# Adding the two expert results of each token in PSUM instead of on VectorE and GpSimd

**Trace summary.** How to read it: one execution, slowest core, us unless ns; L and a number is a source line. 1 busy time by engine, 2 the same in 40 slices (tenths; PEclk the granted TensorE clock), 3 DMA queues, 4 the chain that set the end, 5 groups by cost and what they waited for, 6 DMA issues and landing times.

```text
span 256.7 us, 5302 instructions
## 1 busy us (share of the span) xinstructions
PE 199.0 (78%) x1744; PEld 165.9 (65%) x1744; DVE 170.9 (67%) x524; ACT 119.3 (46%) x255; POOL 145.4 (57%) x150
## 2 busy tenths in 40 slices
PE   0389999999999899594954673936999999898052
PEld 0235979998999798554641521405999999897021
DVE  2979856381259342977877878531899999898054
ACT  2474076123300540538478370703788888786000
POOL 3059999599999330002777777100266767667350
PEclk9999999999999999998567575965899999999655
DMA  6900014260011011180111113226787876781283
GB/s 165 350 6 0 3 26 160 82 244 5 0 41 43 1 33 43 33 298 0 52 53 52 52 52 93 67 88 212 234 287 231 270 256 217 259 282 55 78 323 123
DMA packets 21258, 31.25 MB, mean 122 GB/s; under 512 B 3432, under 2 KB 10864, under 8 KB 21104
## 3 DMA queue, kind: packets, MB, share of 16 engines
q1 hardware_dynamic: 18096, 24.12, 28.2%
q0 software_dynamic: 2272, 4.69, 5.5%
q10 hardware_dynamic: 864, 2.10, 2.3%
HBM read 13.92 MB, written 6.73 MB: 80 GB/s over the span
## 4 chain that ended last, share of the span: by engine, by line
PE 22%; DVE 21%; POOL 17%; SPq 12%; DMA 11%; issue 9%; ACT 6%; ACTq 0%; DVEq 0%; POOLq 0%
POOL ar_t L332 15%; PE ps L1070 11%; SPq L391 6%; SPq L386 3%; DMA bandf<-in_band 3%; DMA rank_rows<-ar_t,xs 3%; PE ps L1023 2%; DMA ar_qf<-rank_rows 2%; DVE ar_t L982 2%; DMA xs<-expert_rows 2%; ACT ar_t L601 2%; PE ps L1237 2%; SPq L379 2%; DVE ar_t L995 2%; PE ps L1097 2%
## 5 line engine op out<-in xcount | busy, mean ns | idle before, releaser
L332 POOL TENSOR_TENSOR ar_t<-bandf,pwt 128x640 f32<-128x640 f32 (+1 forms) x56 | 60.3, 1119 | 13.0 <-DVE ar_ln L714 13.0
L473 POOL DMA_INDIRECT rank_rows<-ar_t,xs x39 | 38.9, 996 | 40.0 <-DVE ar_t L995 39.4
L1070 PEld LDWEIGHTS ps<-ar_x,ar_t 128*128 128x128 f32 x480 | 54.4, 190 | 1.7 <-issue 1.3
L1070 PE MATMUL ps<-ar_x,ar_t 128*128 128x128 f32 (+2 forms) x480 | 55.2, 274 | 0.2
L468 POOL DMA_INDIRECT expert_rows<-ar_t,rt x32 | 31.6, 987 | 35.5 <-DVE ar_t L911 27.0
L1023 PE MATMUL ps<-ar_ln 128*128 128x128 f16 x468 | 34.2, 226 | 0.0
L1288 PE MATMUL ps<-w2p,ar_t 128*128 x156 | 32.8, 276 | 0.9 <-DVE ar_t L995 0.9
L1023 PEld LDWEIGHTS ps<-ar_ln 128*128 128x128 f16 x468 | 29.6, 102 | 0.0
L984 DVE SCALAR_TENSOR_TENSOR ar_t<-ar_t 128x512 f16<-128x512 f32 x39 | 27.0, 692 | 1.3
L738 DVE STREAM_TRANSPOSE ar_ln<-ps 128x512 f32<-128x512 f32 x12 | 8.5, 712 | 29.0 <-PE ps L1070 28.8
L490 ACT ACTIVATE ar_t<-ps 128x512 f32<-128x512 f32 x39 | 23.3, 598 | 7.6 <-PE ps L1023 3.0
(11 more groups left out here) (147 smaller groups left out, 341.7 us busy)
## 6 DMA issues: line engine op xcount, KB each, us to landing
ar_ln<-w1p SPq DMA_DIRECT2D x39, 256.0 KB
xs<-expert_rows SPq DMA_DIRECT2D x39, 65.0 KB, 3.4
wst<-in_w SPq DMA_DIRECT2D x8, 256.0 KB, 3.6
ar_ln<-in_w SPq DMA_DIRECT2D x4, 512.0 KB, 5.9
bandf<-in_band SPq DMA_DIRECT2D x3, 640.0 KB, 7.4
ar_ln<-in_x_tok SPq DMA_DIRECT2D x4, 256.0 KB, 4.0
ar_u<-in_x_ch ACTq DMA_DIRECT2D x1, 1024.0 KB, 4.9
ar_qf<-rank_rows SPq DMA_DIRECT2D x4, 256.0 KB, 4.5
```

What stands on the lines that cost most here:

```text
L332: ins = engine.tensor_tensor(out[:, o, g0:g1], band, w.unsqueeze(2).unsqueeze(3).broadcast_to(shape), ALU.mult)
L473: pool.indirect_dma_start(back_d, bass.IndirectOffsetOnAxis(ap=xs[t % XS][:, C + 1:C + 2].bitcast(U32), axis=0), yy[u], None).then_inc(s_y ...
L1070: ins = mm_(out[:, :, y0:y1], th[h % 2][:, at:at + P], xpv[ty][:, :, g, y0 + dy:y1 + dy], start=dy == 2, stop=dy == 1)
```

**Starting point.**

| what | value |
|---|---|
| median of 3 runs | 257.77 us (256.92 to 259.02) |
| time of the profiled execution | 258.47 us |
| its span | 256.7 us |
| mean granted TensorE clock | 0.881 of full |
| PE, DVE, ACT, POOL busy | 78%, 67%, 46%, 57% of the span |
| chain that ended last, DMA `ar_qf<-rank_rows` | 2% of the span |

**Reference program.**

```python
top_w, top_idx = jax.lax.top_k(probs, K)                     # K = 2
h = jax.nn.gelu(jnp.einsum('bsh,ehf->bsef', x, w1) + b1, approximate=False)
expert_out = jnp.einsum('bsef,efh->bseh', h, w2) + b2
sel = jnp.take_along_axis(expert_out, top_idx[..., None], axis=2)
out = jnp.einsum('bskh,bsk->bsh', sel, top_w)
...
t = t + _L0_ffn_ref(_ln_t(t), ...)
x = _from_tokens(t, x)                                       # back to channels
```

**Patch.** The additions of VectorE and GpSimd and their semaphores go. TensorE waits for a quarter's two loads itself, and for each block of 128 tokens makes two products with the identity, one for each half, that accumulate in the same place of PSUM. A product with the block as the stationary side and the identity as the moving side gives the transposed block, as the transpose did.

```diff
-        s_ysum = [sem("y_summed_by_vector"), sem("y_summed_by_pool")]
...
-        def sum_ranks(engine, c):
-
-            a = slice(c * PN, (c + 1) * PN)
-            return engine.tensor_tensor(yb[0][:, a], yb[0][:, a], yb[1][:, a], ALU.add)
...
-            for c in range(1, PC, 2):
-                pool.wait_ge(s_yb[c * CH // PC], 16 * K)
-                sum_ranks(nc.gpsimd, c).then_inc(s_ysum[1], 1)
...
-            for c in range(0, PC, 2):
-                dve.wait_ge(s_yb[c * CH // PC], 16 * K)
-                sum_ranks(v, c).then_inc(s_ysum[0], 1)
-                if c:
-                    result(c - 2)
-                    result(c - 1)
-            result(PC - 2)
-            result(PC - 1)
+            for c in range(PC):
+                result(c)
...
             for c in range(PC):
-                pe.wait_ge(s_ysum[c % 2], c // 2 + 1)
+                pe.wait_ge(s_yb[c * CH // PC], 16 * K)
                 for i in range(PN // P):
                     a = c * PN + i * P
-                    ins = nc.tensor.transpose(ps[c][:, i * P:(i + 1) * P], yb[0][:, a:a + P], ident)
+                    for r in range(K):
+                        ins = mm_(ps[c][:, i * P:(i + 1) * P], yb[r][:, a:a + P], ident, start=r == 0, stop=r == K - 1)
                 ins.then_inc(s_yt, 1)
```

**After the run.** The edit cost 0.73% of the run time.

The changed kernel takes 260.11 us, the median of 20 runs (258.12 to 262.48), against 258.07 us for the kernel before in 20 runs beside it: a ratio of 1.0073, 95% interval 1.0048 to 1.0098. Timed once more beside the kernel before, the ratio was 1.0034 (1.0012 to 1.0057). By the two ratios the change costs 0.9 to 1.9 us; a gain of 0.2 us was forecast.

What follows compares the result with a forecast made beforehand. Only the tail changes and TensorE becomes its limit; with the clock back near 251 VectorE ends level with before, somewhat earlier gains a microsecond, together about 0.2 us less: 257.5 us, between 256.1 and 259.2.

Steps and rivals of the forecast that it cites:

- a product costs what a transpose costs: Tail, TensorE: 32 products replace 16 transposes, 16 more instructions, each about 0.25 us in the tail, 0.14 at full clock.
- The clock: Tail, TensorE: gapless work brings full clock back near 251, so the last quarter costs 1.1 us, VectorE ends near 252.8.
- What set the end: End of the kernel: after VectorE's residual additions until 252.91, the store of the last quarter ends the span.
- What the removed additions were worth: Tail: four VectorE additions (0.43 us each beside quarter 2) and four GpSimd ones go; residual additions about 0.54 us each.
- The slower way that the prediction named: Tail: clock stays at half, product 0.33 us, TensorE ends at 255.7, kernel about 261 us; 0.10 for slower by over 1%.

**Why the prediction was wrong.**

The change was to save the additions of two engines and pay with TensorE work that fits in the same time: 0.2 us less. It costs 0.9 to 1.9 us.

**The step that failed: a product costs what a transpose costs.** The prediction took 32 products for 32 instructions of about 0.25 us, 16 more than the transposes. In the trace after they are 64, so 48 more: a float32 product of this kernel is two TensorE instructions with two weight loads, a float32 transpose one. This is the main cause. TensorE worked for 9.4 us in one piece between the first quarter's landing and the last addition, and VectorE ended 10.0 us after the landing, where it had ended after 7.8. With one product for a block, 32 instructions, and nothing else changed, VectorE ended after 7.0 us and the kernel took 0.9905 of the time before (0.9876 to 0.9934); with 32 transposes in place of the products it ended after 7.3 us, at a ratio of 0.9892 (0.9859 to 0.9926). Both leave the second half out of the sum. The price of a single instruction was near (0.22 us at half clock, 0.25 taken).

The count could be read before. This group of the page of before belongs to a loop of 12 calls with 4 groups of 5 products, 240 in all:

```profile
L1070 PE MATMUL ps<-ar_x,ar_t 128*128 128x128 f32 (+2 forms) x480 | 55.2, 274 | 0.2
```

It has 480 instructions, two for each product (of 112 to 128 columns), and 55.2 us over 480 is 0.115 us for one, 0.23 us for a product, at a granted clock of 1.00. The transposes of a later stage, 32 calls in the code, are 32 instructions in the trace. The rows taken for the price of a product were those of transposes.

The page "FP8 and Floating Point Precision" of the Trainium skill, section "TensorE Precision Notes", gives four passes through the array for true float32. The traces here show a product as two weight loads and two instructions, each as long as a transpose; the passes themselves no run here shows.

**The clock: right in kind, and worth more than thought.** The prediction let the clock rise after some 6 us of unbroken work, near 251. In the trace it went from 0.50 to 1.00 about 250.0, 4.2 us after the first instruction; in a run of the changed kernel with one GpSimd addition more, TensorE needed 10.3 us for the same 64, as the clock rose only 6.0 us after the first. At 0.22 us all 64 would have taken 14 us. With TensorE kept busy ahead of the landing, so that the clock stood at 1.00 throughout, the 64 instructions took 7.6 us and the kernel 0.9959 of the time before (0.9928 to 0.9989). So half clock costs 1.8 us of the 9.4. It is not the main cause: at full clock VectorE still ended 8.3 us after the landing, later than before, and with 32 instructions, of which about two thirds ran at half clock, it ended after 7.0 and 7.3.

**What set the end: missed.** The prediction had the last store end the span. In the kernel before it was GpSimd's closing: the DRAIN record with which each engine closes the program ended at 256.43 on GpSimd, 5.9 us after its last addition, and at 255.44 on SyncE, behind the last store. The change takes GpSimd out of the tail and so gives back 1.0 us of the 2.2 us that VectorE loses. With one GpSimd addition put back late into the changed kernel, GpSimd's DRAIN ended 1.7 us behind SyncE's, the span 0.2 us after it, and the kernel took 1.0160 of the time before (1.0086 to 1.0234).

**What the removed additions were worth: not sized.** The prediction named the last addition and the queue of residual additions behind it, and the time of each, and no sum. With 16 transposes and no sum, VectorE ended 1.0 us earlier than before, and TensorE waited for the second, third and fourth quarters (0.40, 1.03 and 0.21 us): there the landings set the pace, as the prediction had it for the kernel before.

**What stays open.** The tail accounts for 1.2 us of the change in the first pair of profiles, and the two measurements, 1.9 and 0.9 us, lie on both sides of it. The tail itself varies with the clock: in the changed kernel with the late GpSimd addition the clock rose 6.0 us after the first instruction, before that addition ran, and SyncE's closing came 13.5 us after the landing, where it came 12.6 us after it in the first profile of the change. With that closing the tail would cost about 2.1 us, by estimate (1.2 and 0.9). What sets the moment of the rise, no run shows. Ahead of the tail the last scatter began between 237.6 and 240.5 us in the undisturbed profiles, with the same instructions ahead of it: TensorE's waits for tile rows differ, and so does the time at which its clock rises for the expert tiles. The three kernels without the sum had it at 237.6 to 237.8 and gained, by their medians, 0.6 to 0.9 us more than their tails explain; but the changed kernel with the late addition, which makes the sum, also had it at 237.6, so the gain cannot be put down to the missing sum, and its cause stays open.

The slower way that the prediction named, half clock and 0.33 us a product, gave about 261 us, near the 260.11 measured, by luck: the clock did rise, and a product took 0.43 us at half clock and 0.22 at full.

**What to carry to other kernels.**

Count the TensorE instructions of a float32 product in the trace before pricing one, by the calls in the code against the rows of its line: here a product was two and a transpose one, so a sum folded into products cost four times the instructions of the transposes that it replaced. Look up the granted clock of the stretch: here TensorE had been idle for 7.3 to 7.4 us, and its first 4.2 to 6.0 us of work ran at half clock. And look at what closes the program: in this kernel a GpSimd instruction that ended less than 5.9 us before SyncE's closing lengthened the span, though nothing waited for its result.

**What the runs showed of the hardware that was not expected.**

GpSimd's closing DRAIN ended 5.9 us after its last instruction in every trace, whether that was an addition or a scatter: 5.89 us behind an addition in the kernel before, 5.87 behind a scatter in the changed one, 5.87 behind the single addition put back.

Transposes alone brought the clock up. In the run with 32 transposes, TensorE in stretches of the tail:

```profile
243.40:244.40 1.00, 1.00 (x5) 0.50 1.04 365
...
248.40:248.60 0.20, 0.20 (x4) 0.74 0.08 31
248.60:248.80 0.20, 0.20 (x4) 1.00 0.95 358
```

The granted clock went to 1.00 at about 248.5, after 5.1 us in which TensorE had made nothing but transposes, with one wait of 0.23 us. The page "TensorE: Matmul & The Clock Gate" of the Trainium skill, section "Part 4: PE-mode transpose", says that the full clock does not engage for them; here the measurement decides. With 16 transposes and waits between the quarters the clock stayed at 0.50 to the end.
